# Moving the output projection and residual of a batch into the next iteration of an attention loop

**Profile.** The page is one execution under the profiler, slowest core; times in us unless marked ns, Lnnn a source line. Parts: engine busy times, 40 slices in busy tenths (PEclk is TensorE's granted clock), DMA queues, the critical chain, the costliest instruction groups (busy, mean ns, idle before and its releaser), DMA issues.

```text
span 640.7 us, 14358 instructions
## 1 busy us (share of the span) xinstructions
PE 569.6 (89%) x4957; PEld 461.5 (72%) x4957; DVE 442.7 (69%) x757; ACT 348.6 (54%) x646; POOL 355.7 (56%) x435
## 2 busy tenths in 40 slices
PE   2468899889989989989989999868899999999997
PEld 2145667666666666666666666637899999999997
DVE  7666888788788788788788887753465465554541
ACT  2124677677677677677677676666233334334331
POOL 6644655355455455455465464043676766767763
PEclk9777999999999999999999999989899999999999
DMA  8200012112112112112111111112000000000000
GB/s 274 106 1 1 7 39 77 52 45 79 51 43 77 50 48 72 50 55 65 50 60 60 36 61 53 61 36 69 18 34 17 17 33 16 16 33 16 16 34 34
DMA packets 34885, 31.42 MB, mean 49 GB/s; under 512 B 7267, under 2 KB 33523, under 8 KB 34853
## 3 DMA queue, kind: packets, MB, share of 16 engines
q1 hardware_dynamic: 34852, 30.99, 14.9%
HBM read 17.61 MB, written 12.85 MB: 48 GB/s over the span
## 4 chain that ended last, share of the span: by engine, by line
PE 48%; issue 20%; POOL 17%; DVE 11%; ACT 2%; DMA 1%; DVEq 0%; POOLq 0%; SPq 0%; ACTq 0%
PE mb L953 22%; PE s L953 17%; PE po L953 3%; POOL onT L399 3%; POOL tok L464 3%; POOL tok L465 3%; PE mb L1034 3%; DVE nmax L760 2%; POOL qk L441 2%; POOL rstd L476 1%; POOL X L428 1%; DVE rot L777 1%; ACT hf L660 1%; POOL var L473 1%; PE mb L1150 1%
## 5 line engine op out<-in xcount | busy, mean ns | idle before, releaser
L760 DVE TENSOR_REDUCE nmax<-s 128x4 f32<-128x1024 f32 x128 | 156.2, 1220 | 11.7 <-PE s L953 11.3
L545 ACT ACTIVATE prob<-s 128x1024 f32<-128x1024 f32 x128 | 132.2, 1033 | 47.5 <-PE s L953 47.2
L953 PE MATMUL s<-hT,tok 128*128 128x256 f32 x768 | 103.5, 285 | 0.0
L953 PE MATMUL mb<-w,qst 128*128 128x256 f32 x512 | 95.5, 284 | 2.2 <-POOL kst L510 2.2
L953 PEld LDWEIGHTS s<-hT,tok 128*128 128x128 f32 x768 | 96.5, 191 | 1.0 <-issue 1.0
L953 PE MATMUL mb<-wqkv,hT 128*128 128x512 f32 (+1 forms) x384 | 82.0, 356 | 0.0
L1034 PE MATMUL mb<-ident,tok 128*128 128x128 f32 x512 | 71.6, 284 | 11.4 <-POOL tok L466 10.3
L953 PEld LDWEIGHTS mb<-w,qst 128*128 128x128 f32 x512 | 79.5, 190 | 2.8 <-POOL kst L510 2.7
L441 POOL TENSOR_TENSOR qk<-rot 128x512 f32<-128x512 f32 x32 | 41.1, 1283 | 67.2 <-DVE rot L777 54.4
L1034 PEld LDWEIGHTS mb<-ident,tok 128*128 128x128 f32 x512 | 56.3, 143 | 30.2 <-issue 17.5
L953 PE MATMUL mb<-w,kst 128*128 128x256 f32 x256 | 72.5, 283 | 0.0
(11 more groups left out here) (136 smaller groups left out, 956.0 us busy)
## 6 DMA issues: line engine op xcount, KB each, us to landing
mixed<-oT SPq DMA_DIRECT2D x32, 256.0 KB, 2.1
X<-in_x SPq DMA_DIRECT2D x16, 256.0 KB, 2.9
on<-mixed SPq DMA_DIRECT2D x32, 128.0 KB
rbc<-rsums SPq DMA_DIRECT2D x32, 128.0 KB
out<-rot SPq DMA_DIRECT2D x16, 256.0 KB, 2.2
prob<-in_ada SPq DMA_DIRECT2D x2, 512.0 KB, 5.5
oT<-in_w SPq DMA_DIRECT2D x1, 1024.0 KB, 9.3
w_raw<-in_w SPq DMA_DIRECT2D x1, 1024.0 KB, 7.3
```

The source lines that it names most:

```text
L545: nc.scalar.activation(prob[:, (p // 2) % 2, 2 * (p % 2):2 * (p % 2) + 2].rearrange("p j t n -> p (j t n)"), s2[:].rearrange("p j t n -> p ...
L760: v.tensor_reduce(dst[:, 8 * u:8 * u + 2, :, i:i + 1], s1[:], AX.X, ALU.max, negate=True).then_inc(maxed, 1)
L953: return nc.tensor.matmul(o, lhs, rhs, start=start, stop=stop, skip_group_check=True)
```

**Old kernel.**

| what | value |
|---|---|
| measured time, median of 3 | 643.53 us (643.27 to 643.97) |
| the profiled execution's own time | 642.54 us |
| its span | 640.7 us |
| TensorE matmul busy | 569.6 us (89%) |
| TensorE weight load busy | 461.5 us (72%) |
| VectorE busy | 442.7 us (69%) |
| ScalarE busy | 348.6 us (54%) |
| GpSimd busy | 355.7 us (56%) |
| DMA queue 1, share of 16 engines | 14.9% |

**Computes.**

```python
x = rmsnorm(x) * (1 + scale_c) + shift_c          # scale_c, shift_c from the condition, quantised weights
# attention block
h = layernorm(x) * (1 + scale1) + shift1
q, k, v = h @ wq + bq, h @ wk + bk, h @ wv + bv
q, k = rotary(q), rotary(k)                       # per head
p = softmax(q @ k.T / sqrt(16), masked)
x = x + (p @ v) @ wo + bo                         # output projection and residual
# feed forward, hidden width 1024
h = layernorm(x) * (1 + scale2) + shift2
out = x + gelu(h @ ff_w1 + ff_b1) @ ff_w2 + ff_b2
```

**Patch.**

`project_out` now works on batch b-2 and stands behind the first two stacks of the second half (`stack(b, s, 1, 0)` and `stack(b, s, 1, 1)`), ahead of `attend(1)`. VectorE's `residual(b - 2)` stands behind `maxima(s, 1)` and no longer ahead of it. The 16 uses are dealt out to the three banks anew: the projection's bank (2) goes next to the transposes of the maxima (`U_MT1`), where it went to the third stack. The last iteration has a second projection, at the old place, and two waits on constants are added at the end of the loop.

```diff
--- before.py
+++ after.py
@@ -246,16 +246,17 @@
             return lambda batch: (s, batch * per + n)
 
         USES = [(0, 1, by(stk_ready[1], 4, 1)), (1, 1, by(stk_ready[1], 4, 2)),
-                (2, 1, by(stk_ready[1], 4, 3)), (0, 1, by(stk_ready[1], 4, 4)),
-                (1, 0, by(mrow_ready, 2, 2)), (2, 3, by(x1_ready, 1, 1)),
-                (0, 2, by(rotated, 2, 1)), (1, 2, by(rotated, 2, 2)),
-                (2, 1, by(mrow_ready, 2, 1)),
-                (0, 1, by(v_ready, 1, 1)),
-                (1, 2, by(stk_ready[0], 4, 1)), (2, 2, by(stk_ready[0], 4, 2)),
-                (0, 2, by(stk_ready[0], 4, 3)), (1, 2, by(stk_ready[0], 4, 4)),
-                (2, -1, by(x2_ready, 1, 1)), (1, 3, by(h_f, 1, 1))]
-        (U_STK1, U_MT1, U_AB, U_QK, U_MT0, U_V, U_STK0, U_WO, U_XT) = (
-            (0, 1, 2, 3), 4, 5, (6, 7), 8, 9, (10, 11, 12, 13), 14, 15)
+                (2, -2, by(x2_ready, 1, 1)),
+                (0, 1, by(stk_ready[1], 4, 3)), (1, 1, by(stk_ready[1], 4, 4)),
+                (2, 0, by(mrow_ready, 2, 2)), (0, 3, by(x1_ready, 1, 1)),
+                (1, 2, by(rotated, 2, 1)), (2, 2, by(rotated, 2, 2)),
+                (0, 1, by(mrow_ready, 2, 1)),
+                (1, 1, by(v_ready, 1, 1)),
+                (2, 2, by(stk_ready[0], 4, 1)), (0, 2, by(stk_ready[0], 4, 2)),
+                (1, 2, by(stk_ready[0], 4, 3)), (2, 2, by(stk_ready[0], 4, 4)),
+                (1, 3, by(h_f, 1, 1))]
+        (U_STK1, U_WO, U_MT1, U_AB, U_QK, U_MT0, U_V, U_STK0, U_XT) = (
+            (0, 1, 3, 4), 2, 5, 6, (7, 8), 9, 10, (11, 12, 13, 14), 15)
 
         x2_bank0 = s1[:, 0].rearrange("p t n -> p (t n)")
 
@@ -818,8 +819,8 @@
                 maxima(s, 0)
                 if last(b):
                     norm2(0)
+                maxima(s, 1)
                 residual(b - 2)
-                maxima(s, 1)
                 maxima_row(b, 1)
                 maxima(s, 2)
                 ab = bank(U_AB)[:].rearrange("p (ab o n) -> p ab o n", ab=2, o=1)
@@ -1115,6 +1116,7 @@
                 attend(0)
                 stack(b, s, 1, 0)
                 stack(b, s, 1, 1)
+                project_out(b, b - 2)
                 attend(1)
                 stack(b, s, 1, 2)
                 stack(b, s, 1, 3)
@@ -1136,7 +1138,9 @@
                 stack(b, f, 0, 2)
                 stack(b, f, 0, 3)
                 attend(7)
-                project_out(b, b - 1)
+                if last(b):
+                    pe.wait_ge(mrow_ready, 2 * NB)
+                    project_out(b + 1, b - 1)
                 x_t(b, l)
                 if last(b):
                     x2_t(1, mb[1])
@@ -1182,6 +1186,7 @@
                     ff1(n, par, i)
                     if isinstance(n, int) and n == 1:
                         if i == 1:
+                            pe.wait_ge(x2_ready, NB - 1)
                             project_out(NB, NB - 1)
                         elif i == 2:
                             pe.wait_ge(x2_ready, NB)
```

**After the run.** Slower: a run takes 4.5% more time than it did.

The changed kernel takes 672.25 us (median of 4 runs, 671.61 to 673.72), the kernel before 643.51 us: a ratio of 1.045, 95% interval 1.0429 to 1.0471, or 28.7 us more. The profiled execution took 672.4 us, its span is 670.6 us. TensorE is busy for longer with the same 4957 matmuls (583.0 us, where it was 569.6), which is the first hint of its clock.

A forecast was written before the change was run, and what follows sets the result against it. Bound taken: a ring of TensorE up to the value projection, VectorE up to batch b+3's normalised input, then TensorE. 1.05 + 0.2 + 0.1 = 1.35 us in 14 iterations, 19 us, shaded, gave 660 us; range 647 to 667.

The forecast's parts named there:

- The old wait would not be saved: End of iteration: TensorE still idles 1.35 us, now for VectorE's normalised input, ending within 0.15 us of the attention output.
- The prediction's way to a faster kernel: Normalised input ready sooner once the loop settles: 1.35 us wait vanishes in some 14 iterations, about 627 us; chance faster 0.09.
- A wait of 1.05 us for the residual: Transposes of the maxima: VectorE's maxima and residual need 2.0 us, TensorE's two stacks cover 0.93; about 1.05 new idle.
- 0.2 us of new wait for the maxima of pair 7: End of iteration: next scores come up against the last maxima, ending at 307.31; estimated 0.2 us of new wait.
- The 0.1 us that the sum then added: A further 0.1 us in the sum per iteration, given without a place of its own.
- 1.35 us an iteration: Total added to each of the 14 iterations that hold the moved projection: 1.05 + 0.2 + 0.1 us.
- The sum of 19 us, shaded to 16.5: 1.35 us in each of 14 iterations, 19 us in all, shaded a little for slack elsewhere.

**Why the prediction was wrong in its size.**

The prediction said slower, 660 us, by a wait that the change adds on TensorE; measured were 672.25 against 643.51 us. The main cause is that wait, 0.99 us per iteration for a residual that VectorE now does behind the maxima of pair 1, while the projection's PSUM bank goes to the transposes that come next in TensorE's stream; and, on top of it, TensorE's lower granted clock that the idling brings, some 10 to 12 of the 28.7 us, which the prediction left out. With the residual alone put back ahead of those maxima the kernel took 650.54 us, where the kernel before took 642.83 on the same chip.

- **The old wait would not be saved: right.** The prediction read that the normalised input ends within 0.15 us of the attention output, so that taking the projection away from behind the wait for the one only uncovers the wait for the other. After the change TensorE waits 1.50 us for the normalised input, where it had waited 1.35 for the attention output. This is where the gain went that the move might have had. The prediction's way to a faster kernel, an input that is ready sooner by itself, did not come about. When the input was put ahead of the attention output's high half on VectorE, with the residual back, an iteration fell from 24.00 to 23.05 us and the kernel took 635.56 us, 0.987 of the time before the change.
- **A wait of 1.05 us for the residual: right.** Measured: 0.99 us of idle, and 1.15 by which the transposes start later behind the stacks (2.08 us against 0.93). Two runs that removed it in different ways bear it out: with the residual put back an iteration at the full clock took 24.00 us, and with the late residual left but the bank dealt to a later use it took 24.62, where the changed kernel takes 25.18.
- **0.2 us of new wait for the maxima of pair 7: too large.** The scores for the maxima that come next behind the transposes start 0.42 us behind the scores ahead of them (325.75 against 325.33 us), and 0.34 us where nothing is waited for: 0.08. The 0.1 us that the sum then added has no row behind it: the signalling was already in the price of the residual's wait. With the residual put back, all that is left at the full clock is 0.13 us an iteration, where these two terms said 0.3.
- **1.35 us an iteration: right for the full clock.** An iteration went from 23.87 us (the mean of the two kinds that alternate) to 25.18, by 1.31. That it comes so close is in part luck: 0.13 where 0.3 stood, and 1.18 where 1.05 did.
- **The sum of 19 us, shaded to 16.5: this is the step that failed.** It multiplied those 1.35 us by 14 iterations and took the clock of the kernel before, 1.00 all through the loop, for granted. After the change 8 of the 13 iterations that can be compared have a granted clock of about 0.94 and last 26.6 to 27.1 us, some 1.5 us longer than the same iteration at 2.4 GHz. As an estimate from these rows it is 13 times 1.31 and 8 times 1.5, that is 17 and 12 us, 29 in all, against the 28.7 measured. (The 13 stretches themselves add to 30.9 us more, since the last two lose somewhat more; the first of them begins 1.4 us sooner after the change.) There was no slack that the shading could have stood for.
- **That it is the clock: shown.** The changed kernel with all its waits, and 14 matmuls an iteration added inside them whose results are overwritten, ran its middle iterations at 25.2 us with a granted clock of 1.00 and took 661.39 us, 18.6 above the kernel before on its chip and so some 10 us less. Seven of the eight falls were gone. More work made it faster.

The Trainium skill, "TensorE: Matmul & The Clock Gate", section "A second HAM failure mode: psum-queue depth-cycling", describes a kernel in which brief idling between groups of matmuls, from cycling through PSUM banks, makes the clock swing between its two levels. This case's trace agrees: with idle of 0.99 and 1.50 us in each iteration the clock swings, and with the waits filled it stays at 1.00 in the loop's middle. Only the shorter of the two comes from a PSUM bank here.

What stays open: with the residual put back and the remaining wait filled, the kernel still took 649.20 us where the kernel before took 642.46 on the same chip. Its profiled execution, at 646.42 us, has iterations 0.16 us longer (24.03 against 23.87), one fall of the clock at the loop's start (1.1 us) and 1.5 us more in the last three stretches. The other three took 648.6 to 649.9 us, and what they lost beyond this was not found. Nor was it run whether the gain of the normalised input put first needs the projection's move at all.

**What to carry to other kernels.**

Before work is taken out from behind a wait, look at what the next instruction in the stream waits for, and when that is ready: if it comes at nearly the same time, the wait only changes its name. When PSUM banks are dealt out anew, measure from the end of the producer to the end of the read-out in the reader's own order, and give the bank to a use that comes later than that. And price a new idle on TensorE twice, once as itself and once for the clock that it may lose; a loop that runs at 1.00 with one long idle, of 1.35 us, in each round need not do so with two.

**What the runs showed of the hardware.**

Two things were not expected.

TensorE's clock fell to its lower level, 1.2 GHz, in a loop whose waits, in its middle, were at most 1.5 us and in which matmuls filled 22 of 25 us. Each of the eight falls began 0.8 to 1.9 us behind the end of the wait for the normalised input and cost about 1.5 us: in one of them 16 matmuls took 1.91 us in place of 1.07, the 8 transposes after them 1.87 in place of 1.09. With the wait of 1.50 us alone, the residual put back, the clock of the profiled execution fell in 3 of 13 iterations.

VectorE's `tensor_scalar` of 128x256 elements takes two quite different times in the changed kernel. This is the line of the normalised input in the view of its tile (shortest, median and longest in ns):

```profile
L879 DVE TENSOR_SCALAR xh<-X,mv,rstd x32: 401/414/1361, 31.8 to 401.5; 128x256 f32 x20, 128x256 f32<-128x256 f32 x12
```

Two in a row took 1.68 us where GpSimd subtracted two tiles beside them, and 0.73 us when GpSimd's subtraction came later. Only the second of the two is slow: the first took 0.41 us, though GpSimd began 0.16 us after it, and the second 1.36. The Trainium skill, "SBUF — State Buffer", section "SBUF: two separate sides", says that VectorE and GpSimd share one pair of SBUF ports, and that an instruction of GpSimd, or one of VectorE in a mode with two ports or with two inputs in SBUF, holds the pair to its end while the other waits. The trace agrees in that the slow instruction, the one that began behind GpSimd's, ends at 324.56, 0.15 us behind it (323.04 and 1.37 us of length). No run here shows which mode VectorE was in, or tells the port apart from another reason why the two should get in each other's way.
